# GNN layer with graph attention on eight cores: 512-column sums for two chunks of nodes, an earlier first product, and packed weight arrays

## The diff under test

In chunks 0 and 1 one matmul of 512 columns takes the high and the low part of `hid` together; the two halves of a PSUM bank then hold the two partial sums, and a chunk fills four banks (0 to 3). ScalarE copies the high sums to `y`, two tiles at a time, and VectorE adds the low ones from PSUM. The last product of chunk 1 goes tile by tile, so that the first two banks are complete halfway. In the first group of `hidden` the high part of `x` is made in two halves, TensorE starts on the passes with the high part and takes the passes with the low part at the end, and 18 products with `W` stand between the identity products and this one. `W` and `b` of layer 0 come in one packed array, the weights and the two short vectors of layer 1 in another, `bv` already spread over the partitions and loaded early.

```diff
--- before.py
+++ after.py
...
@@ -220,8 +220,10 @@
         gx_in = raw_words.rearrange("p (t f) -> p t f", f=F)
         gpT = raw_words[:, 0:RT * P].rearrange("p (t w) -> p t w", w=P)
         gid_row = raw_words[:, RT * P:RT * P + N]
-        wq_in, wk_in, wv_in, w0f = (w_in[:, q] for q in range(4))
-        bq_in, bk_in, bb_in = vecs[:, 0:2], vecs[:, 2:4], vecs[:, 4:6]
+        w0f, b0b = first_in[:, 0:KT * F].rearrange("p (k f) -> p k f", f=F), first_in[:, KT * F:KT * F + F]
+        wq_in, wk_in, wv_in = (second_in[:, q * KT * F:(q + 1) * KT * F].rearrange("p (k f) -> p k f", f=F) for q in range(3))
+        bq_in, bk_in = (second_in[:, 3 * KT * F + q * KT:3 * KT * F + (q + 1) * KT] for q in range(2))
+        bb_in = vecs[:]
         res, fin = y[:, 0:2 * QT, :], y[:, 2 * QT:4 * QT, :]
 
         def own_degrees(k):
...
@@ -374,7 +378,7 @@
 
 
 
-        SUMS_BANK = (0, 2, 2, 0)
+        SUMS_BANK = (0, 0, 2, 0)
         KT_BANK = ((5, 6), (7, 5), (5, 6), (2, 3))
         T_BANK = 6
         SCORE_BANK = (7, 5, 6, 7, 7, 5, 6, 7)
@@ -406,16 +410,11 @@
         @block.sync
         def _(sp):
             sp.dma_start(table_i[:, 0, :], ptr[None, :]).then_inc(ptr_loaded, 16)
-            sp.dma_start(w0f, W0.rearrange("(k p) f -> p k f", p=P)).then_inc(w0_loaded, 16)
+            sp.dma_start(first_in[:], first).then_inc(first_loaded, 16)
             for g in range(GROUPS):
                 sp.dma_start(xt_in(g), x_t[g]).then_inc(xt_loaded[g], 16)
-                if g == 0:
-                    sp.dma_start(b0b[:], b0[None, :].to_broadcast((P, F))).then_inc(b0_loaded, 16)
-            for w, dram in ((wq_in, Wq), (wk_in, Wk), (wv_in, Wv)):
-                sp.dma_start(w, dram.rearrange("(k p) f -> p k f", p=P)).then_inc(weights_loaded, 16)
-            with nc.allow_non_contiguous_dma("short columns"):
-                sp.dma_start(bq_in, bq.rearrange("(k p) -> p k", p=P)).then_inc(weights_loaded, 16)
-                sp.dma_start(bk_in, bk.rearrange("(k p) -> p k", p=P)).then_inc(weights_loaded, 16)
+            sp.dma_start(second_in[:], second).then_inc(weights_loaded, 16)
+            sp.dma_start(bvs[:], bv).then_inc(bv_loaded, 16)
 
             sp.wait_ge(branch_ready, 1)
             flag = sp.value_load(irregular[0:1, 0:1], min_val=0, max_val=1)
...
@@ -610,10 +607,29 @@
 
             pe.wait_ge(ident_ready, 1)
             keep_busy(O_BANK, ident[:], ident[:], 12)
+            pe.wait_ge(w0_split, 1)
+            keep_busy(O_BANK, w0_hi[:, 0, 0:P], w0_hi[:, 0, :], 18)
+
+            def hidden_first():
+
+                pe.wait_ge(w0_split, 2)
+                both = [(w, k) for w in (w0_hi, w0_lo) for k in range(KT)]
+                for h in range(2):
+                    pe.wait_ge(xt_hi_ready, h + 1)
+                    for q in range(2 * h, 2 * h + 2):
+                        bank, col = hid_bank(0, q)
+                        for i, (w, k) in enumerate(both):
+                            nc.tensor.matmul(ps[:, bank, col:col + F], xT_hi[:, 0, k, q * P:(q + 1) * P], w[:, k, :],
+                                             start=(q % 2 == 0 and i == 0), stop=False, skip_group_check=True)
+                pe.wait_ge(xt_lo_ready, 1)
+                for q in range(GT):
+                    bank, col = hid_bank(0, q)
+                    for k in range(KT):
+                        last = nc.tensor.matmul(ps[:, bank, col:col + F], xT_lo[:, 0, k, q * P:(q + 1) * P], w0_hi[:, k, :],
+                                                start=False, stop=(k == KT - 1), skip_group_check=True)
+                    last.then_inc(hid_done, 1)
 
             def hidden(g):
-                if g == 0:
-                    pe.wait_ge(w0_split, 2)
                 pe.wait_ge(xt_lo_ready, g + 1)
                 if g >= 2:
                     pe.wait_ge(hsum_ready, 2 * (g - 1))
@@ -623,12 +639,13 @@
                             lambda xt, k: xt[:, g % 2, k, q * P:(q + 1) * P],
                             lambda w, k: w[:, k, :]).then_inc(hid_done, 1)
 
-            for g in range(GROUPS):
+            hidden_first()
+            for g in range(1, GROUPS):
                 hidden(g)
 
             def weight_products():
 
-                pe.wait_ge(weights_loaded, 16 * 5)
+                pe.wait_ge(weights_loaded, 16)
                 pe.wait_ge(ones_ready, 1)
                 pe.wait_ge(weights_products, 1)
                 pe.wait_ge(hsum_ready, 2 * GROUPS)
@@ -649,6 +666,23 @@
                     last = nc.tensor.matmul(ps[:, 7, 4:5], ones[:], bb_in[:, k:k + 1], start=(k == 0), stop=(k == KT - 1))
                 last.then_inc(weights_sums, 1)
 
+            def layer0_wide(k, r, g):
+
+                pe.wait_ge(at_ready, k + 1)
+                if (r, g) == (1, 0):
+                    pe.wait_ge(sums_free, 2)
+                if (r, g) == (1, GROUPS - 1):
+                    steps = [(q, t) for t in range(GT) for q in range(GT)]
+                else:
+                    steps = [(q, t) for q in range(GT) for t in range(GT)]
+                for q, t in steps:
+                    first, final = g == 0 and q == 0, g == GROUPS - 1 and q == GT - 1
+                    last = nc.tensor.matmul(ps[:, t, :], at[:, k % AT, q, t * P:(t + 1) * P], hid[:, GT * g + q, :],
+                                            start=first, stop=final)
+                    if final and r == 1 and t == 1:
+                        last.then_inc(half_summed, 1)
+                last.then_inc(at_used, 1)
+
             def layer0_products(k, bank, g):
 
                 pe.wait_ge(at_ready, k + 1)
@@ -807,7 +841,7 @@
                         pe.wait_ge(hid_lo_ready, 2 * (g + 1))
                     if g == 0 and r >= 2:
 
-                        pe.wait_ge(sums_free, 2 if r == DG - 1 else 4)
+                        pe.wait_ge(sums_free, 3 if r == DG - 1 else 4)
 
                     if (r, g) == (2, DG):
                         pe.wait_ge(weights_split, 1)
@@ -821,7 +855,10 @@
                         keys_and_scores(1)
                     if (r, g) == (3, DG + 2):
                         transpose_keys(2)
-                    layer0_products(k, SUMS_BANK[r], g)
+                    if r < 2:
+                        layer0_wide(k, r, g)
+                    else:
+                        layer0_products(k, SUMS_BANK[r], g)
                     if (r, g) == (0, GROUPS - 1):
                         weight_products()
                         for group in LARGE:
...
@@ -937,7 +974,10 @@
                     act.wait_ge(hid_done, GT * (g - 1))
                 nc.scalar.copy(xT_hi[:, g % 2], xt_in(g)).then_inc(xt_hi_ready, 1)
 
-            xt_hi(0)
+            act.wait_ge(xt_loaded[0], 16)
+            for h in range(2):
+                half = slice(h * CW // 2, (h + 1) * CW // 2)
+                nc.scalar.copy(xT_hi[:, 0, :, half], xt_in(0)[:, :, half]).then_inc(xt_hi_ready, 1)
             xt_hi(1)
 
             def hidden_hi(g):
@@ -980,6 +1020,15 @@
                                                     accum_out=degp[:, GT * g + q, r:r + 1])
                     last.then_inc(counted, 1)
 
+                def take_high(r):
+                    for h in range(QT):
+                        if (r, h) == (1, 0):
+                            act.wait_ge(half_summed, 1)
+                        else:
+                            act.wait_ge(at_used, LAST[r] + 1)
+                        nc.scalar.copy(y[:, GT * r + QT * h:GT * r + QT * (h + 1), :],
+                                       ps[:, QT * h:QT * (h + 1), 0:F]).then_inc(high_sums, 1)
+
                 def take_sums(r):
                     act.wait_ge(at_used, LAST[r] + 1)
                     for b in range(2):
@@ -1036,9 +1085,9 @@
                     if item == ("own", DG, DG - 1):
 
                         weights_high()
-                        take_sums(0)
+                        take_high(0)
                     if item == ("product", 3, 0):
-                        take_sums(1)
+                        take_high(1)
                     if item == ("product", 2, DG - 1):
                         keys_hi(0)
                     if item == ("product", 2, DG):
...
@@ -1251,6 +1300,12 @@
                         dve.wait_ge(stats_ready, t + 1)
                         nc.vector.bn_aggr(xmean[:, t, :], xstats[:, t, :]).then_inc(var_ready, 1)
 
+                def add_sums(r, h):
+
+                    dve.wait_ge(high_sums, QT * r + h + 1)
+                    rows = y[:, GT * r + QT * h:GT * r + QT * (h + 1), :]
+                    tt(rows, ps[:, QT * h:QT * (h + 1), F:2 * F], rows, ALU.add).then_inc(sums_free, 1)
+
                 def layer0_residual(r):
                     if r < DG - 1:
                         dve.wait_ge(sums_free, 2 * (r + 1))
@@ -1383,8 +1438,15 @@
                         edges(n, PRODUCTS.index(n))
                     elif kind != "product" and kind != "natural":
                         degrees(n, kind, r, g)
```

(52 more changed lines are left out.)

## The computation

```python
x = _layernorm(x + gnn(x, adj, W, b), axis=-1)             # layer 0, N = 4096, F = 256
x = _layernorm(x + attention(x, adj, adj, ptr, Wq, bq, Wk, bk, Wv, bv), axis=-1)   # layer 1

def gnn(x, adj, W, b):
    A = (adj != 0).astype(x.dtype)                          # 4096 x 4096
    hidden = x @ W + b
    return A @ hidden / jnp.sum(A, axis=0)[:, None]

def attention(x, b, edge_encoding, ptr, Wq, bq, Wk, bk, Wv, bv):
    graph_id = jnp.searchsorted(ptr, jnp.arange(n), side='right') - 1
    mask = graph_id[:, None] == graph_id[None, :]           # 32 graphs
    query, key, value = x @ Wq.T + bq, x @ Wk.T + bk, x @ Wv.T + bv
    a = jnp.where(mask, query @ key.T * scale, 0.0)
    scores = (a + b + edge_encoding) * jnp.where(mask, 1.0, -1000000.0)
    return (softmax(scores, axis=-1) * mask) @ value
```

## The kernel as it stood

| what | us |
|---|---|
| time, median of 3 runs (lowest to highest) | 265.41 (263.42 to 265.49) |
| the profiled execution | 265.28 |
| its span on the slowest core (all cores) | 263.5 (257.3 to 263.5) |
| TensorE matmul busy | 229.4 (87%) |
| VectorE busy | 163.2 (62%) |
| ScalarE busy | 145.7 (55%) |
| GpSimd busy | 53.2 (20%) |
| DMA, mean over the span | 272 GB/s, 71.66 MB |

### Its profile

How to read it: one execution, slowest core, us unless ns; L and a number is a source line. 1 busy time by engine, 2 the same in 40 slices (tenths; PEclk the granted TensorE clock), 3 DMA queues, 4 the chain that set the end, 5 groups by cost and what they waited for, 6 DMA issues and landing times.

```text
span 263.5 us, 4461 instructions; the slowest of 8 cores (257.3 to 263.5 us)
## 1 busy us (share of the span) xinstructions
PE 229.4 (87%) x1710; PEld 222.3 (84%) x1710; DVE 163.2 (62%) x291; ACT 145.7 (55%) x371; POOL 53.2 (20%) x58
## 2 busy tenths in 40 slices
PE   6599999999999999899559999999977749898870
PEld 6598999999999999899559999998966749787860
DVE  2459795535542553243338887648677884899484
ACT  2356628913799561398886359333525245967500
POOL 1049999000000000000000220003005220570002
PEclk9689999999979999999959999999997797997795
DMA  6998999999999989999999999999799899930002
GB/s 107 300 330 264 311 299 323 332 335 341 332 279 321 354 305 276 308 336 341 335 343 323 308 351 317 332 310 353 239 277 317 277 135 252 365 159 1 0 5 85
DMA packets 14877, 71.66 MB, mean 272 GB/s; under 512 B 1922, under 2 KB 5250, under 8 KB 7810
## 3 DMA queue, kind: packets, MB, share of 16 engines
q1 hardware_dynamic: 14850, 71.31, 85.4%
HBM read 70.78 MB, written 0.52 MB: 271 GB/s over the span
## 4 chain that ended last, share of the span: by engine, by line
PE 50%; DMA 19%; DVE 16%; ACT 8%; issue 3%; POOL 3%; SPq 1%; DVEq 0%; POOLq 0%; ACTq 0%
PE ps L658 25%; DMA raw<-in_adj_t 13%; PE ps L602 12%; PE ps L674 7%; DMA sc<-in_adj_own 4%; ACT counted_edges L979 3%; DVE least L1229 3%; PE ps L753 3%; DVE at L1159 2%; DMA raw<-in_x_t 2%; DVE xT_lo L1151 2%; POOL hid L505 1%; DVE own_at L1203 1%; ACT xT_hi L938 1%; ACT sc L1016 1%
## 5 line engine op out<-in xcount | busy, mean ns | idle before, releaser
L658 PE MATMUL ps<-hid,at 128*128 128x256 f32 x1024 | 126.1, 285 | 6.8 <-DVE at L1159 6.7
L658 PEld LDWEIGHTS ps<-hid,at 128*128 128x128 f32 x1024 | 125.0, 194 | 7.5 <-issue 6.0
L1159 DVE TENSOR_SCALAR at<-raw 128x2048 fp32r<-128x2048 f32 x32 | 40.7, 1271 | 44.4 <-DMA raw<-in_adj_t 38.4
L979 ACT ACTIVATE counted_edges<-raw 128x512 uint8<-128x512 f32 x64 | 39.5, 619 | 35.8 <-DVE raw L1209 35.6
L979 ACT ACTIVATE counted_edges<-at 128x512 uint8<-128x512 f32 x72 | 44.5, 621 | 18.9 <-DVE at L1159 18.1
L542 POOL TENSOR_TENSOR rstd<-xmean,consts 128x4 f32<-128x4 f32 (+1 forms) x5 | 4.0, 802 | 147.1 <-DVE xmean L1252 147.1
L505 POOL TENSOR_TENSOR hid<-hsum,hid 128x512 fp32r<-128x512 f32 x16 | 28.6, 1832 | 15.2 <-ACT hid L947 15.2
L1209 DVE TENSOR_SCALAR raw<-raw 128x2048 f32<-128x2048 f32 (+1 forms) x17 | 19.7, 1161 | 14.4 <-DMA raw<-in_adj_t 14.2
L674 PE MATMUL ps<-hid,own_at 128*128 128x256 f32 x128 | 21.0, 336 | 8.2 <-DVE own_at L1203 8.2
L674 PEld LDWEIGHTS ps<-hid,own_at 128*128 128x128 f32 x128 | 20.0, 242 | 9.0 <-DVE own_at L1203 9.0
L602 PE MATMUL ps<-w_hi,xT_hi 128*128 128x256 f32 x64 | 14.4, 309 | 4.5 <-DVE xT_lo L1151 4.4
(11 more groups left out here) (178 smaller groups left out, 289.9 us busy)
## 6 DMA issues: line engine op xcount, KB each, us to landing
raw<-in_adj_t SPq DMA_DIRECT2D x49, 1024.0 KB, 10.9
raw<-in_adj_own SPq DMA_DIRECT2D x6, 1024.0 KB, 14.7
raw<-in_x_t SPq DMA_DIRECT2D x8, 512.0 KB, 10.0
xk<-in_x SPq DMA_DIRECT2D x4, 512.0 KB, 7.5
sc<-in_adj_own SPq DMA_DIRECT2D x4, 512.0 KB, 10.0
raw<-in_adj_t SPq DMA_DIRECT2D x3, 512.0 KB, 6.5
y<-in_adj_t SPq DMA_DIRECT2D x3, 512.0 KB, 14.2
out<-y SPq DMA_DIRECT2D x2, 256.0 KB, 2.4
```

Of the source, the lines that this page charges most:

```text
L658: last = nc.tensor.matmul(ps[:, bank + t // 2, (t % 2) * F:(t % 2 + 1) * F], at[:, k % AT, q, t * P:(t + 1) * P], hid[:, GT * g + q, half ...
L979: last = nc.scalar.activation(counted_edges[:, q, :], edges[:, q, :], ACT.Copy, accum_out=degp[:, GT * g + q, r:r + 1])
L1159: ts(at[:, k % AT], raw[:, n % RAW], 0.0, None, ALU.not_equal).then_inc(at_ready, 1)
```

## Forecast, written ahead of the run

The prediction took TensorE and the adjacency stream to bound the kernel in turn. From 265.4 us it took 3.3 for the start and 0.6 for the clock, giving 261.5 us, range 258.0 to 265.0.

## Timing with the edit

The edit cost 2.3% of the run time.

The changed kernel took 269.95 us (median of 4 runs, 269.38 to 270.48), the kernel before 264.88 us beside it (4 runs, 263.42 to 265.49). The medians are 1.9% apart. The measured ratio, which rests on two of the four runs (270.22 and 270.48 us), is 1.0228, with an interval of [1.0169, 1.0288]: slower by about 2%, where 261.5 us was forecast. The profiled execution took 270.22 us; its slowest core, core 1, has a span of 268.3 us. In each of the four runs two to four pairs of neighbouring cores had a mean granted clock near 0.84, against 0.92 to 0.96 on the cores of the kernel before, so the clock has to be told here.

A forecast was written before the change was run, and what follows sets the result against it.

The forecast's parts named there:

- the clock: TensorE from the start of the kernel: kept busy, it should stay at full clock, where the granted clock had been 0.54.
- The start: First group of `hidden`: 3 to 4 us sooner on TensorE, about 3.3 us let through by GpSimd and ScalarE; stream 1 to 2 us earlier.
- a wait of VectorE, 3.38 us in chunk 1: Chunk 1, before a buffer refill: an earlier TensorE removes this wait, so about 3 us reaches the later DMA-bound stretch.
- The wide matmuls: Sums in chunks 0 and 1: almost no gain, as 512 columns take 238 ns, twice the 120 ns of 256.
- The drains: Chunk 1's high sums, whose banks chunk 3 needs: TensorE will wait about 3.3 us for copy and add.
- The later wait: TensorE in the later DMA-bound stretch: its 5.86 us wait has room for the 3.3 us drain wait.
- The 0.6 us of clock: After TensorE's later wait: a shorter wait may keep some clock, up to 1 us, entered as 0.6 in the sum.
- The rival that the forecast named: Both drains: VectorE held by ScalarE, stream loses 3.3 us each, start returns 3: 269 us; slower by over 1% given 0.06.

## Review

### Why the prediction was wrong

**The step that failed: the clock.** The forecast held that TensorE, kept busy from the start, would stay at full clock. The edit did take away the 0.5 stretch at the start. But in every one of the first four runs, two to four of the four pairs of neighbouring cores were granted a lower clock instead, in the profiled execution 0.81 from about 12 us to about 174 us. Such a pair is called low here (mean clock of one of its cores under 0.88, where the cores of the kernel before had 0.92 to 0.96). This is the main cause of the measured outcome, 269.95 us for 264.88. In one and the same execution the four cores at 0.81 took 263.3 to 268.3 us, while the four cores without it took 251.9 to 259.7 us. The time is that of the slowest core, so one pair is enough: run again later, the changed kernel took 261.52 and 265.22 us in the runs without such a pair, and 268.93 and 270.95 us in the runs with one, beside 266.64 us (median of 13) for the kernel before.

**How the low clock costs.** A matmul of 512 columns takes 263 ns at 0.81 and 227 ns at full clock. TensorE then falls behind the adjacency stream: between 60 and 140 us VectorE of core 1, the slowest, waits 12.6 us for it before it can refill a buffer (1.9 us on the best core), and between 80 and 100 us the DMA engines are busy 0.73 to 0.86 of the time on the four cores at 0.81, against 0.99 or 1.00 on the four others.

**What brings it.** The change, and not the chip alone: on one chip the changed kernel without the products of `W` ahead of the first group had low pairs in 6 of 6 runs, beside 0 of 7 of the kernel before, and on another the changed kernel had them in 2 of 4, beside 0 of 13. Within the change its parts were tried apart. With the wide sums added to the kernel before and nothing else, no pair was low in four runs (263.68 us). With TensorE's start put back to that of before and all the rest of the change kept, none was low in nine runs (262.51 us), but on a chip on which the changed kernel itself was not run. With the early start and narrow sums, 2 of 20 pairs were low, in 2 of 5 runs. With early start and wide sums together, 14 of 32 pairs of the changed kernel were low, and 10 of 24 where the products of `W` were left out. So the early start is needed for it to come often, as far as these runs go; that the wide sums add to it is likely and not shown (6 of 6 runs against 2 of 5). A lower clock is not a property of these edits only: on one chip the kernel before had low pairs in 2 of 12 runs, at 274.46 and 274.86 us.

**What stays open.** In the profiled executions the clock fell at 12 us, before the first wide matmul at 33 us or later, so why the wide sums would raise the odds is not explained; a carry-over from the execution before was not tried. The packed arrays were never taken out of a kernel with the early start, so their part is not known. Leaving out the identity products ahead of the first data, or half of them, gave 0 fallen pairs of 72 on two chips, but beside them on one chip the changed kernel itself had only 2 of 16. That these products are what matters is likely and not shown.

**The theory formed after the result fell as well in part.** It said that unbroken work of TensorE is the condition. A core that had been idle for 0.59 us in the microsecond before went to 0.81 all the same, a core that had been busy without a pause stayed at 1.00, and keeping TensorE of the kernel before busy brought the low clock in 1 of 5 runs.

**The start was priced rightly, for a full clock, though one step of its working missed.** The forecast gave 3.3 us for an earlier first group, no clock of 0.5 and earlier loads. With the start and the packed arrays but narrow sums, the ratio of the runs without a low pair is 0.9892 [0.9860, 0.9923], which is 2.9 us of 264.65, and on core 3 the first chunk's sums began at 34.08 us for 37.20. The forecast let this gain through because an earlier TensorE would remove a wait of VectorE, 3.38 us in chunk 1, for TensorE. That wait did not go: with this start and narrow sums it is 2.4 to 5.2 us on the eight cores, and 2.1 to 5.4 us before. VectorE and the stream came earlier too. Not all of the gain is the start's: with the start put back the kernel still had a ratio of 0.9921 [0.9896, 0.9946].

**The wide matmuls were priced a little low.** The forecast said that 512 columns cost as much as twice 256, from score products at 238 ns against 120 ns. In the sums they took 227 ns against 240 for a pair, 1.68 us less in the first chunk. The score products, which multiply other operands, still take 238 ns (5.72 us for 24) and were no exact model for them. On the time of the kernel this hardly shows: 0.9969 [0.9929, 1.0009] for the wide sums alone. The Trainium skill, "TensorE: Matmul & The Clock Gate", section "Wait — 56ns, not 53.3ns?", states a column part plus about 2.5 ns for each matmul; an estimate by it is 109 ns for 256 columns and 216 ns for 512. The trace has 120 and 227 ns, about 11 ns more at either width. Doubling the columns adds 107 ns, so an estimate from the two is that 13 ns are paid for each matmul, once in place of twice in the wide form.

**The drains were priced about rightly.** The forecast let TensorE wait 3.3 us for the second drain. In the profiled execution it waited 3.80, 3.11 and 2.83 us on three cores at full clock and 1.31 us on the fourth, which had waited 2.39 us for VectorE just ahead. The later wait, 5.86 us before, shrank to 1.97 us on that core and 1.84 us on another, so the drain was paid from it, as forecast. The 0.6 us of clock that the shorter wait was to keep are not visible as a gain: on the best core the clock between 130 and 140 us rose from 0.66 to 1.00, but between 100 and 110 us it fell from 1.00 to 0.83. The rival that the forecast named, VectorE held up by ScalarE in both drains, would have given about the measured time by another way. The hold is there: between 60 and 140 us VectorE waits 7.2 to 7.4 us for ScalarE's copies on the cores at full clock, and 9.6 to 12.1 us on those at 0.81. But with the wide sums alone VectorE waits 7.2 to 7.5 us for them too, and that kernel was no slower than the one before.

### What to carry to other kernels

When you take idle time out of TensorE on all eight cores, look afterwards at the granted clock of every core, not only at that of the slowest: a level of 0.81 that lasts through most of the kernel can take back more than the edit gave (here the time rose by some 5 us where it was to fall by about 4), and one pair of cores is enough to set the time. When one execution holds cores at both clocks, it is its own control; compare all of the one kind with all of the other, and not the best core alone (here 251.9 us, where another core at full clock took 259.7 us). Judge such a change by how many runs and pairs fall, on more than one chip, for a median of three or four runs can come out on either side.

### What the runs showed of the hardware

- TensorE has a third granted level, 0.81, which in the profiled execution of the changed kernel came at 12 us and left at about 174 us; it took pairs of neighbouring cores (0 and 1, 4 and 5), with the other pair of the same die at a mean clock of 0.93 or above. In other runs both pairs of a die were low.
- At 0.81 the cost depends on the width: 256 columns take 133 ns for 120 (4.27 us and 3.83 us for 32), which is 11% more, 512 columns 263 ns for 227, which is 16% more.
- A short clock of 0.5 at the start was no sign of a slow core: without the products of `W`, core 4 had 0.52 between 8 and 11 us and a span of 253.7 us, and core 2 had 1.00 there, then fell to 0.81 and had 265.4 us.
